# Two stacked attention layers on eight cores: where layer 1's inverse sums and output projections stand in the order of work, and how its last outputs are formed

## The chip, the cores and the metric
The kernel runs on one Trainium2 chip (trn2), on all 8 of its cores. Each core computes one batch element of 1024 tokens by 128 features, and the cores exchange nothing. The metric is the device time of the slowest core in microseconds (us).

## The reference
Two layers of four-headed attention (head size 32) under an adjacency mask. Layer 0 clips its scores, sets the masked ones to -10, and has a layer norm with gamma and beta inside; layer 1 masks with minus infinity. Around each layer stands a residual and a layer norm. Cut to what matters here, with x the output of layer 0's stage:

```python
scores = einsum('bhnd,bhmd->bhnm', q, k) / sqrt(HD)
scores = where(adj == 0, -inf, scores)
attn = softmax(scores, axis=-1)
out = einsum('bhnm,bhmd->bhnd', attn, v)         # context, by token and head
out = out @ wo.T + bo
x = layernorm(x + out)                           # (x - mean) / sqrt(var + 1e-5)
```

## The kernel before
Every engine has its own program, written out by hand, and they meet in counting semaphores. Tokens come in eight tiles of 128. A *unit* is one head of one query tile (1024 keys), so layer 1 has 32 units; a *group* g (the loop variable `g`) is a pair of units, 2g and 2g+1, so a query tile is two groups.

**A group in layer 1.** TensorE scores the pair into four PSUM banks, 0 to 3 (`score1`). VectorE adds the mask, takes the maximum and writes to one of four `stage` buffers (`mask_max`, L662), once per unit. ScalarE exponentiates the unit in place and sums each row (`exp1`). One group later TensorE transposes each unit in two halves (`turn`, L385; fills named `W{u}.0` and `W{u}.1`), and ScalarE copies half 0 and VectorE half 1 into `ring` (`copy_turned`). Four groups behind a tile's first scores, `mix` (L402) multiplies the turned tile with V, half a tile per group, into bank 6 (MIX1), where the four tiles of one half of the tokens lie side by side; the last tile goes to bank 0 (LAST). So TensorE's order in a group is: scores of g, turns of pair g-1, half a mix.

**Normalising.** The context comes out unnormalised and transposed. The inverse row sums are made per column group of `GROUPS` = tiles 0 to 3, 4 to 6, and 7: `invert` on VectorE, `spread_inverse` on GpSimd, `turn_inverse` on TensorE (L416, fills `R0`, `R1`, `R2`), `take_inverse` on ScalarE (L847), and `norm_context` on VectorE (L686), which multiplies. `project_out1` then projects (L336, fills `O1.0` to `O1.2`), `add_residual` (L599) adds x plus bias from `x_bo`, `take_stats` (L616) and `take_moments` (L624) take mean and variance, `deviation` on ScalarE (L855, L857) makes the reciprocal deviation, `normalise` (L649; `off_mean` and `over_deviation` on GpSimd for the first group) writes `y`, and SP stores it (L258).

**The turning banks.** Three banks, 5, 7 and 4 (`TURNS`), take the fills of `IN_TURN` by turns. `wait_bank` makes a fill wait until the fill three places earlier has been taken by its engine: ScalarE for `W.0` and `R`, VectorE for `W.1` and `O`. `BETWEEN` puts `R0` behind the four turned halves of group 9, `O1.0` behind those of group 11, `R1` behind those of group 15. So each of these three waits for the `W.1` three places back, a half that was filled in the same group and that VectorE copies only behind its two `mask_max` of that group. VectorE's program for group 12 is `mask_max(24)`, `mask_max(25)`, `add_residual(1, 0)`, then the copies.

**The tail.** Behind group 16's turns come the two halves of mix 6 and the first half of mix 7, then `project_out1(1)` for tiles 4 to 6, `R2`, the second half of mix 7, and `project_out1(2)`.

**Layer 0** already forms its later outputs as opened sums: `open_block` puts `x_bo` into a PSUM bank by a product with the identity (L343), `context_terms` (L350) adds the projection, and VectorE takes statistics out of the bank.

Of the kernel before, what the change touches and what calls it, by code (L numbers as in the profile page):

```python
# [12 lines left out]
P = 128  # L13
N = 1024
HALF = N // 2
T = N // P
# [6 lines left out]
UNITS = 32  # L23
# [12 lines left out]
GROUPS = ((0, HT), (HT, T - 1), (T - 1, T))  # L36
# [42 lines left out]


# [5 lines left out]
BETWEEN = {9: "R0", 11: "O1.0", 15: "R1"}  # L86
IN_TURN = ["Q1x.1", "Q1y.1"] + [name for g in range(1, PAIRS + 1) for name in turned_group(g) + [BETWEEN.get(g)] if name] + ["O1.1"]


def taker(name):  # L90
# [14 lines left out]
    + [(name, TURNS[n % 3], taker(name)) for n, name in enumerate(IN_TURN)]  # L105
    + [("R2", LAST + 1, "act"), ("O1.2", LAST + 2, "dve")]
# [23 lines left out]
def build(nc):  # L130
# [16 lines left out]
    with ExitStack() as ctx:  # L147
# [62 lines left out]
        def cols_of(tiles):  # L210
            return slice(tiles[0] % HT * P, ((tiles[1] - 1) % HT + 1) * P)

# [49 lines left out]
        def _(pe):  # L262
# [67 lines left out]
            def project_out(layer, part):  # L330

                name = f"O{layer}.{part}"
                tiles = tiles_of(layer, part)
                half = tiles[0] // HT
                for t in range(tiles[0] % HT, tiles[0] % HT + tiles[1] - tiles[0]):
                    mm = pe.matmul(bank_of(name)[:, t * P:(t + 1) * P], ctx_t[:, half, t * P:(t + 1) * P], w_t[f"O{layer}"],  # L336
                                   start=True, stop=True)
                mm.then_inc(filled, 1)

            def open_block(block):  # L340

                first, last = BLOCKS[block]
                pe.matmul(bank_of(f"O0.{block}")[:, 0:(last - first) * P], ident[:, :],  # L343
                          x_bo[:, first:last, :].rearrange("p t f -> p (t f)"), start=True, stop=False, skip_group_check=True)

            def context_terms(block, context, close):
                tiles = BLOCKS[block][1] - BLOCKS[block][0]
                for i in range(HT):
                    t = i % tiles
                    mm = pe.matmul(bank_of(f"O0.{block}")[:, t * P:(t + 1) * P], context[:, i * P:(i + 1) * P], w_t["O0"],  # L350
                                   start=False, stop=close and i == HT - 1, skip_group_check=True)
                if close:
                    mm.then_inc(filled, 1)
# [25 lines left out]
            def turn(u):  # L379
                pe.wait_ge(l1_exped, u + 1)  # L380
                for c in range(2):
                    name = f"W{u}.{c}"
                    wait_bank(name)
                    for t in range(HT):
                        mm = pe.transpose(bank_of(name)[:, t * P:(t + 1) * P],  # L385
                                          stage[:, u % STAGE, (HT * c + t) * P:(HT * c + t + 1) * P], ident[:, :])
                    mm.then_inc(filled, 1)

            def mix(qt, c):
                name = f"W{HEADS * qt + HEADS - 1}.{c}"  # L390
                pe.wait_ge(taken[taker(name)], taken_by(name))
                if c == 0:
                    if qt == 0:
                        pe.wait_ge(taken["dve"], taken_by("V1.1"))
                    if qt == HT:
                        pe.wait_ge(l1_normed, 1)
                    if qt == T - 1:
                        pe.wait_ge(l1_masked, UNITS)
                target = bank[:, MIX1 if qt < T - 1 else LAST, :]
                for kt in range(HT * c, HT * c + HT):  # L400
                    for h in range(HEADS):
                        mm = pe.matmul(target[HD * h:HD * (h + 1), (qt % HT) * P:(qt % HT + 1) * P],  # L402
                                       v_tok[1][:, kt, HD * h:HD * (h + 1)],
                                       ring[:, (HEADS * qt + h) % RING1, kt * P:(kt + 1) * P],
                                       start=(kt == 0), stop=(kt == T - 1))
                if c:
                    mm.then_inc(l1_mixed, 1)

            def turn_inverse(group):
                name = f"R{group}"  # L410
                pe.wait_ge(l1_spread, group + 1)
                if group < 2:
                    wait_bank(name)
                tiles = GROUPS[group]
                for t in range(tiles[0] % HT, tiles[0] % HT + tiles[1] - tiles[0]):
                    mm = pe.transpose(bank_of(name)[:, t * P:(t + 1) * P], norm_row[:, 0, t * P:(t + 1) * P], ident[:, :])  # L416
                mm.then_inc(filled, 1)

            def project_out1(group):
                if group < 2:  # L420
                    wait_bank(f"O1.{group}")
                pe.wait_ge(l1_normed, group + 1)
                project_out(1, group)
# [36 lines left out]
            open_block(1)  # L460
            pe.wait_ge(l0_added, added_by(11))
            context_terms(1, ctx_t[:, 1, :], True)
# [4 lines left out]
            open_block(2)  # L467
            pe.wait_ge(l0_added, added_by(13))
            context_terms(2, parts[:, 0, :], True)
# [5 lines left out]
            open_block(3)  # L475
            context_terms(3, parts[:, 2, :], False)
            pe.wait_ge(l0_scaled, PAIRS)
            context_terms(3, parts[:, 3, :], True)
# [22 lines left out]
            for g in range(PAIRS + 2):  # L501
                if g < PAIRS:
                    if g:
                        pe.wait_ge(l1_masked, 2 * g)
                    if g == T:
                        pe.wait_ge(taken["act"], taken_by("Q1y.1"))
                    score1(g)
                if 1 <= g <= PAIRS:
                    turn(2 * g - 2)
                    turn(2 * g - 1)  # L510
# [5 lines left out]
                if g == 9:  # L516
                    turn_inverse(0)
                if g == 11:
                    project_out1(0)
                if g == 15:  # L520
                    turn_inverse(1)
                if g >= 3:
                    mix((g - 3) // 2, (g - 3) % 2)
            project_out1(1)
            turn_inverse(2)
            mix(T - 1, 1)
            project_out1(2)

        @block.vector
        def _(dve):  # L530
# [71 lines left out]
            def take_stats(layer, part, which, tiles):  # L602
                n = norm_at(layer, part, which)

                banked = layer == 0 and part > 0 and which == 0
                if banked:
                    dve.wait_ge(filled, filled_by(f"O0.{part}"))
# [6 lines left out]
                for t in range(*tiles):  # L614
                    i = t - tiles_of(layer, part)[0]
                    dve.bn_stats(stats[:, n, i, :], bank_of(f"O0.{part}")[:, i * P:(i + 1) * P] if banked else y[:, t, :])\  # L616
# [27 lines left out]
            def normalise(layer, part):  # L644
                n = norm_at(layer, part, 1 if layer == 0 else 0)
                dve.wait_ge(rstd_made, n + 1)
                target = y if layer else x_tok
                for i, t in enumerate(range(*tiles_of(layer, part))):
                    op = dve.tensor_scalar(target[:, t, :], y[:, t, :], moments[:, n, i, 0:1], rstd[:, n, i:i + 1],  # L649
# [32 lines left out]
            def norm_context(group):  # L682
# [3 lines left out]
                dve.tensor_tensor(ctx_t[:, tiles[0] // HT, cols_of(tiles)], bank[:, LAST if group == 2 else MIX1, cols_of(tiles)],  # L686
# [65 lines left out]
            for g in range(PAIRS + 1):  # L752
                if g < PAIRS:
                    mask_max(2 * g)
                    mask_max(2 * g + 1)
                if g == 0:
                    take_v("V1.1")
                if g == 12:
                    add_residual(1, 0)
# [9 lines left out]
                if g in (13, 14):  # L769
                    take_stats(1, 0, 0, (2 * g - 26, 2 * g - 24))  # L770
                if g == 14:
                    invert(1)
                if g == 15:
                    take_moments(1, 0, 0)
# [12 lines left out]
        @block.scalar  # L787
        def _(act):
# [52 lines left out]
            def take_inverse(group):  # L841
                name = f"R{group}"
                act.wait_ge(filled, filled_by(name))
                if group == 1:
                    act.wait_ge(l1_normed, 1)
                cols = cols_of(GROUPS[group])
                act.activation(norm_row[:, 1, cols], bank_of(name)[:, cols], ACT.Copy).then_inc(taken["act"], 1)  # L847
# [39 lines left out]
            for g in range(PAIRS + 1):  # L887
                if g:
# [8 lines left out]
                if g == 9:  # L897
                    take_inverse(0)
                if g == 15:
                    take_inverse(1)  # L900
            deviation(8)
            take_inverse(2)
            deviation(9)
            deviation(10)

        @block.gpsimd
        def _(pool):
# [58 lines left out]
            def spread_inverse(group):  # L966
                pool.wait_ge(l1_recip, 2 * group + 2)
                if group == 1:
# [38 lines left out]
            spread_inverse(2)  # L1007

# [36 lines left out]
```

## Time and profile before

| | before |
|---|---|
| median of 2 runs | 168.82 us (167.97 to 169.67) |
| profiled execution, its time | 167.54 us |
| profiled execution, span of the slowest core (core 2) | 165.7 us |
| spans of the eight cores | 162.0 to 165.7 us |
| mean granted TensorE clock per core | 0.978 (core 2) to 0.993 (core 3) |
| busy in core 2: TensorE, VectorE, ScalarE, GpSimd | 145.0, 133.0, 118.0, 37.6 us |

The span runs from a core's first to its last instruction. The profiled execution's own time is 1.84 us above it. Busy time says how long an engine worked, not whether something waited for it; the timeline of one engine gives for each piece of work the idle time before it and who ended it, and the table of stretches gives the busy time of every engine between two moments. A piece "x16" is a run of 16 instructions; pieces overlap a little, as matmuls are pipelined. A product of 32-bit operands is recorded as two instructions, a transpose as one.

### The profile page before, as it was taken

The page shows a single profiled execution, that of the slowest core. Times are in us where ns is not written, and L with a number is a line of the kernel's source. Part 1 is how long each engine was busy: PE and PEld are TensorE (multiplying, and loading weights), DVE is VectorE, ACT ScalarE, POOL GpSimd, SP SyncE. Part 2 cuts the span into 40 slices and gives each one's busy share as a digit, 9 for nine tenths or more (in the row PEclk, how much of TensorE's full clock was granted, in tenths as well). Part 3 has the DMA queues.
Part 4 walks back from the last instruction along what each step waited for, and adds up shares of the span by engine and source line. Part 5 has one row for each costly group of instructions (what it writes and reads, how often), then busy time and mean ns, then how long its engine had stood idle before and what let it go on. Part 6 is the DMA issues. An engine that isn't in the chain of part 4 may idle for free. (4 is left out here: it accounts for less than half of the span.)

```text
span 165.7 us, 4146 instructions; the slowest of 8 cores (162.0 to 165.7 us)
## 1 busy us (share of the span) xinstructions
PE 145.0 (88%) x1676; PEld 83.2 (50%) x1676; DVE 133.0 (80%) x252; ACT 118.0 (71%) x197; POOL 37.6 (23%) x41
## 2 busy tenths in 40 slices
PE   7759999999998998998898999999699649996970
PEld 2316222232444445775445677666476525665850
DVE  1255999999999999778689989898949482999463
ACT  3135699999979999636399988888848616788511
POOL 4500005567544966402000000000200000001320
PEclk9987999999999999999999999999999996999999
DMA  4899858059980000000000000000000000000022
GB/s 101 175 160 160 116 154 152 0 70 119 159 171 0 4 0 4 0 0 0 4 2 0 4 0 4 2 0 4 0 4 0 0 0 4 0 6 0 6 63 63
DMA packets 5715, 7.08 MB, mean 43 GB/s; under 512 B 192, under 2 KB 4288, under 8 KB 5696
## 3 DMA queue, kind: packets, MB, share of 16 engines
q0 software_dynamic: 3152, 4.19, 18.2%
q1 hardware_dynamic: 2544, 2.62, 6.1%
q8 instruction: 13, 0.21, 0.6%
q14 instruction: 6, 0.05, 0.1%
HBM read 10.49 MB, written 0.52 MB: 66 GB/s over the span
## 5 line engine op out<-in xcount | busy, mean ns | idle before, releaser
L662 DVE CUSTOM_DVE_ANT_0 stage<-bank,bias_mask 128x1024 f32<-128x1024 f32 x32 | 37.9, 1222 | 12.2 <-issue 8.8
L829 ACT ACTIVATE stage<-stage,row_max 128x1024 f32<-128x1024 f32 x32 | 36.3, 1139 | 2.7 <-DVE row_max L662 2.7
L808 ACT ACTIVATE ring<-stage 128x1024 f32<-128x1024 f32 x32 | 32.5, 1047 | 7.2 <-DVE stage L575 6.6
L385 PEld LDWEIGHTS bank<-ident,stage 128*128 128x128 f32 x256 | 27.4, 141 | 16.6 <-ACT stage L829 9.7
L385 PE MATMUL bank<-ident,stage 128*128 128x128 f32 x256 | 33.0, 279 | 2.4 <-DVE y L599 2.3
L839 ACT ACTIVATE ring<-bank 128x512 f32<-128x512 f32 x32 | 19.1, 597 | 17.0 <-PE bank L385 17.0
L672 DVE COPY ring<-bank 128x512 f32<-128x512 f32 x32 | 20.7, 684 | 2.7 <-PE bank L385 2.7
L575 DVE SCALAR_TENSOR_TENSOR stage<-bank,clip_mask 128x1024 f32<-128x1024 f32 x16 | 18.9, 1218 | 3.5 <-PE bank L286 3.5
L286 PE MATMUL bank<-q_t,k_t 32*128 32x128 f32 (+2 forms) x256 | 19.3, 417 | 1.6 <-DVE q_t L695 0.9
L369 PE MATMUL bank<-k1x_t,q1x_t 32*128 32x512 f32 x64 | 19.0, 670 | 1.3 <-ACT k1y_t L794 0.8
L931 POOL TENSOR_TENSOR ctx_t<-ctx_t,scaled 128x512 f32<-128x512 f32 x10 | 12.9, 1286 | 30.8 <-DVE scaled L592 30.8
L369 PE MATMUL bank<-k1y_t,q1y_t 32*128 32x512 f32 x64 | 19.0, 671 | 0.0
L575 DVE SCALAR_TENSOR_TENSOR stage<-bank,late_mask 128x1024 f32<-128x1024 f32 x16 | 18.7, 1210 | 0.0
L325 PE MATMUL bank<-ring,v_tok 128*32 128x128 f32 (+2 forms) x256 | 17.0, 382 | 1.9 <-DVE scaled L592 1.0
L973 POOL TENSOR_TENSOR norm_row<-inv_sum,ones 128x512 f32<-128x512 f32 (+2 forms) x3 | 2.3, 756 | 70.0 <-DVE inv_sum L679 70.0
L402 PE MATMUL bank<-ring,v_tok 128*32 128x128 f32 x512 | 17.7, 282 | 0.0
L310 PE MATMUL bank<-ring,ones 128*32 128x512 f32 x128 | 17.0, 603 | 0.0
L286 PEld LDWEIGHTS bank<-q_t,k_t 32*128 32x128 f32 x256 | 9.6, 188 | 12.6 <-DVE stage L575 9.8
L402 PEld LDWEIGHTS bank<-ring,v_tok 128*32 128x32 f32 x512 | 13.5, 112 | 2.5 <-issue 2.2
L325 PEld LDWEIGHTS bank<-ring,v_tok 128*32 128x32 f32 x256 | 6.8, 109 | 13.1 <-DVE scaled L592 7.8
L814 ACT ACTIVATE norm_row<-bank 128x512 f32<-128x512 f32 x16 | 9.4, 585 | 1.9 <-PE bank L310 1.8
L818 ACT ACTIVATE norm_row<-norm_row 128x512 f32<-128x512 f32 x16 | 10.1, 630 | 0.5
(91 smaller groups left out, 152.4 us busy)
## 6 DMA issues: line engine op xcount, KB each, us to landing
bias_mask<-adj POOLq DMA_DIRECT2D x1, 2048.0 KB, 17.5
clip_mask<-adj_t POOLq DMA_DIRECT2D x1, 1024.0 KB, 15.8
c_in<-pack_c SPq DMA_DIRECT2D x1, 704.0 KB, 7.6
clip_mask<-adj_t POOLq DMA_DIRECT2D x2, 256.0 KB, 7.2
clip_mask<-adj_t POOLq DMA_DIRECT2D x1, 512.0 KB, 11.2
x_tok<-x SPq DMA_DIRECT2D x1, 512.0 KB, 5.4
b_in<-pack_b SPq DMA_DIRECT2D x1, 448.0 KB, 6.8
a_in<-pack_a SPq DMA_DIRECT2D x1, 387.0 KB, 3.0
```

Of the source, the lines that this page charges most:

```text
L286: mm = pe.matmul(bank[:, 2 * slot0(2 * g + h // 2) + h % 2, i * cols:(i + 1) * cols], k0_t[rows, (kt + i) * P:(kt + i + 1) * P], q0_t[rows ...
L310: mm = pe.matmul(bank[HD * h:HD * (h + 1), SUMS, :], ones[:, :], ring[:, (2 * p + h // 2) % RING0, (h % 2) * HALF:(h % 2 + 1) * HALF], sta ...
L325: mm = pe.matmul(bank[HD * h:HD * (h + 1), MIX0, i * cols:(i + 1) * cols], v_tok[0][:, kt + i, HD * h:HD * (h + 1)], ring[:, (2 * p + h // ...
L369: mm = pe.matmul(bank[:, 2 * i + c, :], q1_t[w][rows, qt * P:(qt + 1) * P], k1_t[w][rows, :], start=True, stop=True)
L385: mm = pe.transpose(bank_of(name)[:, t * P:(t + 1) * P], stage[:, u % STAGE, (HT * c + t) * P:(HT * c + t + 1) * P], ident[:, :])
L402: mm = pe.matmul(target[HD * h:HD * (h + 1), (qt % HT) * P:(qt % HT + 1) * P], v_tok[1][:, kt, HD * h:HD * (h + 1)], ring[:, (HEADS * qt + ...
L575: dve.scalar_tensor_tensor(out=stage[:, u % STAGE, :].rearrange("p (h n) -> p h n", h=2), in0=bank[:, 2 * slot0(u):2 * slot0(u) + 2, :], s ...
L662: dve.tensor_tensor_reduce(out=stage[:, u % STAGE, :], in0=bank[:, 2 * (u % 2):2 * (u % 2) + 2, :].rearrange("p h n -> p (h n)"), in1=bias ...
L672: dve.tensor_copy(ring[:, u % RING1, HALF:N], bank_of(name)).then_inc(taken["dve"], 1)
L808: act.activation(ring[:, u % RING0, :], stage[:, u % STAGE, :], ACT.Exp, scale=EXP_SCALE0).then_inc(l0_exped, 1)
L829: act.activation(stage[:, u % STAGE, :], stage[:, u % STAGE, :], ACT.Exp, bias=row_max[:, u:u + 1], scale=-1.0, accum_out=row_sum[:, u:u + ...
L839: act.activation(ring[:, u % RING1, 0:HALF], bank_of(name), ACT.Copy).then_inc(taken["act"], 1)
```

## The change
Layer 1 alone is touched, apart from the helpers that both layers use.

`GROUPS` becomes tiles 0 to 3, 4 and 5, 6, and 7, as layer 0's `BLOCKS` are. `FIRST` takes the place of `BETWEEN`: `R0`, `O1.0` and `R1` stand right behind the scores of groups 10, 12 and 14 and ahead of the turned halves of the group, so the fill three places back is one of the group before. The other engines follow: ScalarE takes R0 and R1 ahead of its copies of groups 10 and 14, and R2 ahead of those of group 16; VectorE adds the first residual between the two `mask_max` of group 12, inverts group 1 in group 12 and group 2 in group 14, and normalises context group 1 in group 14; the statistics of the first output move from groups 13 and 14 to 12 and 13, its moments from 15 to 13, and `deviation(8)` from behind the loop to the end of group 13.

In the tail, the second half of mix 6 and `R2` (into the free quarter of bank 6) come ahead of the last turns, and `W31.1` goes to bank 3. The outputs of groups 1, 2 and 3 are opened sums in banks 1, 2 and 5: `open_sum` adds `x_bo`, `context_terms` the projection; `add_residual` is gone for them, `take_stats` and `normalise` read PSUM. SP makes four stores in place of three.

```diff
-GROUPS = ((0, HT), (HT, T - 1), (T - 1, T))
+GROUPS = ((0, HT), (HT, 6), (6, 7), (7, T))
-BETWEEN = {9: "R0", 11: "O1.0", 15: "R1"}
-IN_TURN = ["Q1x.1", "Q1y.1"] + [name for g in range(1, PAIRS + 1) for name in turned_group(g) + [BETWEEN.get(g)] if name] + ["O1.1"]
+FIRST = {10: "R0", 12: "O1.0", 14: "R1"}
+IN_TURN = ["Q1x.1", "Q1y.1"] + [name for g in range(1, PAIRS + 1) for name in [FIRST.get(g)] + turned_group(g) if name]
+LAST_TURNED = IN_TURN.pop()
+IN_TURN.append("R3")
...
+            def project_later(group):
+                if group < 3:
+                    pe.wait_ge(l1_masked, UNITS + 1 - 2 // group)
+                else:
+                    pe.wait_ge(taken["dve"], taken_by(f"W{UNITS - 2}.1"))
+                pe.wait_ge(inputs_biased, 6)
+                open_sum(1, group)
+                pe.wait_ge(l1_normed, group + 1)
+                context_terms(1, group, ctx_t[:, 1, cols_of(GROUPS[group])], True)
...
+                if g == 10:
+                    turn_inverse(0)
+                if g == 12:
+                    wait_bank("O1.0")
+                    pe.wait_ge(l1_normed, 1)
+                    project_out(1, 0)
+                if g == 14:
+                    turn_inverse(1)
+                turn(2 * g - 2)
+                turn(2 * g - 1)
                 if g >= 3:
                     mix((g - 3) // 2, (g - 3) % 2)
-            project_out1(1)
+            mix(6, 1)
             turn_inverse(2)
+            turn(UNITS - 2)
+            turn(UNITS - 1)
+            project_later(1)
+            turn_inverse(3)
+            mix(T - 1, 0)
             mix(T - 1, 1)
-            project_out1(2)
+            project_later(2)
+            project_later(3)
...
-                    op = dve.tensor_scalar(target[:, t, :], y[:, t, :], moments[:, n, i, 0:1], rstd[:, n, i:i + 1],
+                    target, source = (y[:, t, :], bank_of(f"O1.{part}")[:, i * P:(i + 1) * P]) if layer else (x_tok[:, t, :], y[:, t, :])
+                    op = dve.tensor_scalar(target, source, moments[:, n, i, 0:1], rstd[:, n, i:i + 1],
...
-            for g in range(PAIRS + 1):
-                if g < PAIRS:
-                    mask_max(2 * g)
-                    mask_max(2 * g + 1)
+            for g in range(PAIRS):
+                mask_max(2 * g)
+                if g == 12:
+                    add_residual(1, 0)
+                mask_max(2 * g + 1)
...
-            norm_context(1)
-            invert(2)
-            add_residual(1, 1)
-            take_stats(1, 1, 0, tiles_of(1, 1))
+            invert(3)
+            norm_context(2)
+            copy_turned(UNITS - 2)
+            copy_turned(UNITS - 1)
+            take_stats(1, 1, 0, GROUPS[1])
             take_moments(1, 1, 0)
-            norm_context(2)
             normalise(1, 1)
-            add_residual(1, 2)
-            take_stats(1, 2, 0, tiles_of(1, 2))
-            take_moments(1, 2, 0)
-            normalise(1, 2)
+            norm_context(3)
+            for group in (2, 3):
+                take_stats(1, group, 0, GROUPS[group])
+                take_moments(1, group, 0)
+            for group in (2, 3):
+                normalise(1, group)
...
             for g in range(PAIRS + 1):
+                if g in (10, 14, PAIRS):
+                    take_inverse((10, 14, PAIRS).index(g))
                 if g:
                     copy_turned(2 * g - 2)
...
+                if g == 13:
+                    deviation(8)
```

## Rows read from the trace of the kernel before

**Rows 1.** The page: engine busy time, and granted TensorE clock in forty slices.
```profile
PE 145.0 (88%) x1676; PEld 83.2 (50%) x1676; DVE 133.0 (80%) x252; ACT 118.0 (71%) x197; POOL 37.6 (23%) x41
...
PEclk9987999999999999999999999999999996999999
```

**Rows 2.** Stretches of layer 1, core 2: window, length, busy per engine, clock.
```profile
111.23:115.24 4.01, 4.01 (x60) 2.83 (x56) 3.48 (x7) 3.45 (x7) 0.00 (x0) 1.00 0.02 4
115.24:121.45 6.21, 4.64 (x64) 3.25 (x61) 5.06 (x11) 5.42 (x11) 1.04 (x1) 1.00 0.00 0
...
125.47:131.97 6.50, 5.17 (x68) 3.80 (x64) 4.95 (x9) 4.93 (x10) 0.00 (x0) 1.00 0.00 0
131.97:139.00 7.03, 4.77 (x60) 3.25 (x56) 4.27 (x7) 2.53 (x5) 0.00 (x0) 0.91 0.01 2
139.00:144.00 5.00, 5.00 (x60) 3.08 (x56) 2.84 (x5) 2.89 (x5) 0.00 (x0) 0.79 0.00 0
...
148.02:154.15 6.13, 4.54 (x64) 3.15 (x60) 5.37 (x16) 5.31 (x11) 1.47 (x2) 1.00 0.00 0
154.15:165.70 11.55, 6.36 (x125) 5.31 (x121) 5.79 (x20) 2.86 (x9) 1.84 (x3) 0.97 0.17 48
```

**Rows 3.** Timeline of TensorE, core 2: start, duration, work, [idle before, releaser].
```profile
119.88 0.63 PE L416 MATMUL bank<-ident,norm_row 128*128 128x128 f32 x4 [1.57 <-DVE ring L672]
...
129.87 1.16 PE L336 MATMUL bank<-c_in,ctx_t 128*128 128x128 f32 x8 [1.33 <-DVE ring L672]
...
136.40 1.07 PE L385 MATMUL bank<-ident,stage 128*128 128x128 f32 x8 [2.26 <-DVE y L599]
137.40 1.68 PE L402 MATMUL bank<-ring,v_tok 128*32 128x128 f32 x32
...
152.69 0.52 PE L416 MATMUL bank<-ident,norm_row 128*128 128x128 f32 x3 [1.59 <-DVE ring L672]
```

**Rows 4.** Timeline of VectorE, core 2, same columns.
```profile
119.05 1.28 DVE L672 COPY ring<-bank 128x512 f32<-128x512 f32 x2
...
133.28 1.23 DVE L662 CUSTOM_DVE_ANT_0 stage<-bank,bias_mask 128x1024 f32<-128x1024 f32 x1 [2.86 <-issue]
...
135.57 0.69 DVE L599 TENSOR_TENSOR y<-bank,x_bo 128x512 f32<-128x512 f32 x1
...
153.06 0.37 DVE L624 BATCH_NORM_AGGREGATE moments<-stats 128x2 f32<-128x6 f32 x4
```

**Rows 5.** Timeline of TensorE, core 3, around the same wait.
```profile
134.32 1.06 PE L385 MATMUL bank<-ident,stage 128*128 128x128 f32 x8 [2.26 <-DVE y L599]
...
140.34 0.70 PE L369 MATMUL bank<-k1x_t,q1x_t 32*128 32x512 f32 x2
```

**Rows 6.** Timeline of all engines, core 2, the tail.
```profile
158.94 1.08 PE L402 MATMUL bank<-ring,v_tok 128*32 128x128 f32 x32
...
160.48 0.26 DVE L686 TENSOR_TENSOR ctx_t<-bank,norm_row 128x128 f32<-128x128 f32 x1
...
160.79 0.49 PE L336 MATMUL bank<-c_in,ctx_t 128*128 128x128 f32 x2 [0.77 <-DVE ctx_t L686]
...
161.93 0.28 DVE L599 TENSOR_TENSOR y<-bank,x_bo 128x128 f32<-128x128 f32 x1
162.25 0.29 DVE L616 BATCH_NORM_STATS2 stats<-y 128x6 f32<-128x128 f32 x1
...
162.80 0.29 ACT L855 ACTIVATE rstd<-moments,eps_col 128x1 f32<-128x1 f32 x1 [1.67 <-DVE moments L624]
...
163.36 0.35 DVE L649 TENSOR_SCALAR y<-y,moments,rstd 128x128 f32<-128x128 f32 x1 [0.60 <-ACT rstd L857]
```

**Rows 7.** Line 616: count, duration ns min/median/max, first and last start.
```profile
L616 DVE BATCH_NORM_STATS2 stats<-bank x4: 267/290/300, 66.3 to 74.6; 128x6 f32<-128x128 f32 x4
```

**Rows 8.** Timeline of TensorE, core 2, layer 0's opened sum.
```profile
64.68 0.70 PE L343 MATMUL bank<-x_bo,ident 128*128 128x256 f32 x2
65.21 1.05 PE L350 MATMUL bank<-b_in,ctx_t 128*128 128x128 f32 x8
```

More of the change, by code:

```diff
@@ L211, in cols_of, with inverse_at @@
             return slice(tiles[0] % HT * P, ((tiles[1] - 1) % HT + 1) * P)
+        def inverse_at(group):
+            return cols_of(((0, HT), (0, 2), (3, HT), (3, HT))[group])
         def norm_at(layer, part, which):
@@ L332, in project_out, with open_sum, context_terms @@
                 name = f"O{layer}.{part}"
[L333 to L336, printed above, removed]
+                for t in range(HT):
+                    mm = pe.matmul(bank_of(name)[:, t * P:(t + 1) * P], ctx_t[:, 0, t * P:(t + 1) * P], w_t[f"O{layer}"],
                                    start=True, stop=True)
                 mm.then_inc(filled, 1)
-            def open_block(block):
-                first, last = BLOCKS[block]
-                pe.matmul(bank_of(f"O0.{block}")[:, 0:(last - first) * P], ident[:, :],
+            def open_sum(layer, part):
+                first, last = tiles_of(layer, part)
+                pe.matmul(bank_of(f"O{layer}.{part}")[:, 0:(last - first) * P], ident[:, :],
                           x_bo[:, first:last, :].rearrange("p t f -> p (t f)"), start=True, stop=False, skip_group_check=True)
[L346 to L351, printed above, removed]
+            def context_terms(layer, part, context, close):
+                first, last = tiles_of(layer, part)
+                terms = HT if layer == 0 else last - first
+                for i in range(terms):
+                    t = i % (last - first)
+                    mm = pe.matmul(bank_of(f"O{layer}.{part}")[:, t * P:(t + 1) * P], context[:, i * P:(i + 1) * P],
+                                   w_t[f"O{layer}"], start=False, stop=close and i == terms - 1, skip_group_check=True)
                 if close:
@@ L466, in _ @@
             pe.wait_ge(l0_clipped, 31)
-            open_block(2)
+            open_sum(0, 2)
             pe.wait_ge(l0_added, added_by(13))
-            context_terms(2, parts[:, 0, :], True)
+            context_terms(0, 2, parts[:, 0, :], True)
             mix0(15)
@@ L474, in _ @@
             pe.wait_ge(l0_clipped, UNITS)
-            open_block(3)
-            context_terms(3, parts[:, 2, :], False)
+            open_sum(0, 3)
+            context_terms(0, 3, parts[:, 2, :], False)
             pe.wait_ge(l0_scaled, PAIRS)
-            context_terms(3, parts[:, 3, :], True)
+            context_terms(0, 3, parts[:, 3, :], True)
             pe.wait_ge(taken["act"], taken_by("T1.0"))
@@ L500, in _ @@
             pe.wait_ge(taken["act"], taken_by("K1y.b"))
-            for g in range(PAIRS + 2):
-                if g < PAIRS:
[L503 to L510, printed above, removed]
+            for g in range(PAIRS):
+                if g:
+                    pe.wait_ge(l1_masked, 2 * g)
+                if g == T:
+                    pe.wait_ge(taken["act"], taken_by("Q1y.1"))
+                score1(g)
                 if g == 0:
@@ L603, in take_stats @@
                 n = norm_at(layer, part, which)
-                banked = layer == 0 and part > 0 and which == 0
+                banked = part > 0 and which == 0
                 if banked:
-                    dve.wait_ge(filled, filled_by(f"O0.{part}"))
+                    dve.wait_ge(filled, filled_by(f"O{layer}.{part}"))
                 elif which == 0:
@@ L615, in take_stats @@
                     i = t - tiles_of(layer, part)[0]
-                    dve.bn_stats(stats[:, n, i, :], bank_of(f"O0.{part}")[:, i * P:(i + 1) * P] if banked else y[:, t, :])\
+                    dve.bn_stats(stats[:, n, i, :], bank_of(f"O{layer}.{part}")[:, i * P:(i + 1) * P] if banked else y[:, t, :])\
                        .then_inc(stats_made, 1)
@@ L685, in norm_context @@
                 dve.wait_ge(taken["act"], taken_by(f"R{group}"))
-                dve.tensor_tensor(ctx_t[:, tiles[0] // HT, cols_of(tiles)], bank[:, LAST if group == 2 else MIX1, cols_of(tiles)],
+                dve.tensor_tensor(ctx_t[:, tiles[0] // HT, cols_of(tiles)], bank[:, LAST if group == 3 else MIX1, cols_of(tiles)],
                                   norm_row[:, 1, cols_of(tiles)], ALU.mult).then_inc(l1_normed, 1)
@@ L843, in take_inverse @@
                 act.wait_ge(filled, filled_by(name))
-                if group == 1:
+                if group:
                     act.wait_ge(l1_normed, 1)
-                cols = cols_of(GROUPS[group])
-                act.activation(norm_row[:, 1, cols], bank_of(name)[:, cols], ACT.Copy).then_inc(taken["act"], 1)
+                act.activation(norm_row[:, 1, cols_of(GROUPS[group])], bank_of(name)[:, inverse_at(group)], ACT.Copy).then_inc(taken["act"], 1)
             def deviation(n):
@@ L896, in _ @@
                         take_queries(f"Q1{w}.1", q1_t[w][:, HALF:N])
[L897 to L902, printed above, removed]
+                if g == 13:
+                    deviation(8)
             deviation(9)
+            take_inverse(3)
             deviation(10)
+            deviation(11)
         @block.gpsimd
@@ L967, in spread_inverse @@
                 pool.wait_ge(l1_recip, 2 * group + 2)
-                if group == 1:
+                if group:
                     pool.wait_ge(filled, filled_by("R0"))
```

55 lines of the change are left out of this document (29 added, 26 removed).

## The prediction

> **What bounds the kernel now.** I read the page first. TensorE is busy 145.0 of 165.7 us, and its granted clock is at full level but for the start and one slice, the 34th of forty, which stands at 6 tenths [rows 1]. An average of 88% over a whole kernel decides nothing, so I then cut layer 1 into stretches from one group's scores to the next [rows 2]. The undisturbed group takes 4.01 us with TensorE busy for 4.01 of them, VectorE for 3.48 and ScalarE for 3.45: there TensorE is the bound. From its own parts a group is 1.07 us of scores, 1.93 of turns and 1.01 of half a mix. What exceeds 4.01 is what an edit of the order can win: group 9 takes 6.21 (2.20 too much), group 11 6.50 (2.49), group 12 7.03 (3.02), group 13 5.00 (0.99), group 15 6.13 (2.12). Together 10.82 us [rows 2].
>
> The timeline of TensorE says what these are [rows 3]. Group 9: 1.57 us idle until VectorE's ring copy, then R0 for 0.63; sum 2.20. Group 11: 1.33 idle, then O1.0 for 1.16; sum 2.49. Group 15: 1.59 idle, then R1 for 0.52; sum 2.11. Group 12: 2.26 idle until the residual add has emptied O1.0's bank. And in groups 12 and 13 the mix takes 1.68 where the mix of the tail takes 1.08 [rows 3, 6]: the clock had fallen to its lower level, 1.2 GHz of 2.4, right behind that idle time. The mean clock of the stretches is 0.91 and 0.79 [rows 2]. Core 3 had the same 2.26 us of idle time and did not fall. From the end of that wait to group 14's scores it took 134.32 to 140.34, 6.02 us; core 2 took 136.40 to 144.00, 7.60. So the fall cost core 2 1.58 us [rows 2, 3, 5].
>
> The reason for the idle time is VectorE's order. Group 12's scores start at 131.97, its first mask at 133.28, 1.31 later, and its second ends 2.29 behind that start, when the add begins at 135.57 [rows 4]. A fill that needs a half from the same group must wait until about 3.6 plus a copy of 0.60 (two take 1.20 start to start; the row's 1.28 has the overlap in it [rows 4]) from the scores' start, while TensorE reaches it after 1.07 + 1.93 = 3.00.
>
> **The change, part by part.** I lay TensorE's order out anew from group 9's scores at 115.24 [rows 2]. Successive pieces overlap by 0.07 (the mix lasts 1.08 and occupies 1.01), so an operation that finds its operands ready costs its row less 0.07.
>
> Group 9 loses R0 and its wait: 4.01, next scores at 119.25. They wait for the masks of group 9. In the trace these end as the ring copies start, at 119.05 plus the maximum's readout of about 0.08 [rows 4], so just in time.
>
> Group 10 gains R0, 0.63 - 0.07 = 0.56 [rows 3]. The bank it needs was copied by VectorE by 119.65, and TensorE gets there at 120.32. W19.0 waits for ScalarE to take R0. ScalarE has nothing else then, takes an estimated 0.6, and is done near 121.7, against 121.85 on TensorE: no wait. Group 11's scores come at 123.82, group 12's at 127.83. Saved here: 2.20 - 0.56 = 1.64.
>
> Group 12 gains O1.0 for 1.16 - 0.07 = 1.09. The wait moves to W23.0, the fill three places behind it, which waits for the add; queued behind it are W23.1, the half mix and group 13's scores. TensorE is there at 127.83 + 1.07 + 1.09 + 0.97 = 130.96. VectorE starts its first mask at 129.14, ends it half of 2.29 later at 130.29, and adds for 0.69 [rows 4], so until 130.98. I take 0.08 of wait. The bounds are nothing and 1.2, if the second mask still came first. Group 12 costs 1.17 extra, and group 13's scores come at 133.01. What goes: 2.49 + 3.02 + 0.99 = 6.50, so 5.33 is saved, of which 1.58 is the clock.
>
> Groups 13 and 14: VectorE gets more. Group 13's masks start at 134.32 and end at 136.61. Then come two copies (1.20), two statistics (an estimated 0.5) and four moments (0.37 [rows 4]): 138.7. ScalarE stands in `deviation(8)` for these moments, with R1's copy queued behind. The deviation takes 0.56 (162.80 to 163.36 [rows 6]), R1's copy an estimated 0.4: 139.7. TensorE starts group 14 at 137.02, scores until 138.09, turns R1's two tiles in an estimated 0.31 (0.52 for three tiles, less the overlap, by two thirds [rows 3]), two halves until 139.36, and reaches W27.0, which needs R1's bank: wait 0.35. W27.1 waits another 0.06 for ScalarE's W26.0. So 0.31 + 0.41 = 0.72 to 0.8 in place of 2.12; saved 1.36. Bounds of the wait: nothing, and 1.5 if VectorE is late by a mask. Group 15's scores come at 141.80, the end of its mix at 145.82, where before it was 154.15 [rows 2]: 8.33 earlier.
>
> The tail. TensorE: second half of mix 6 1.01, R2 0.20, last turns 1.93, the opened sum of two tiles 0.53 (64.68 to 65.21 [rows 8]), its two terms 0.54 (half of 1.05), R3 0.20, both halves of mix 7 2.02 plus 0.07 to its end. That is 152.3. On the way nothing is late by these times: ScalarE has exponentiated unit 31 by 147.4 against its turn at 148.0, VectorE has copied W31.1 by 149.9 against its mix at 151.2. From the end of the last mix: context product 0.26 and 0.05 of handing over (160.48 to 160.79 [rows 6]); the terms of group 2, whose opening waits for nothing, are behind TensorE by then. The opening of group 3, 0.23 to 0.32 by half of the 0.53, and its terms, 0.49 [rows 6], end some 1.15 behind the mix. Then statistics to normalise start 1.11 (162.25 to 163.36) and 0.35 for the last tile [rows 6]. In between ScalarE serves two deviations, but the first lies earlier. Sum 2.6 to 2.7. Before, from the mix's end at 160.02 to 163.71 it was 3.69 [rows 6]: the product waited 0.46 for group 1's moments, group 1 was normalised ahead of the add, and the add itself was 0.28. New last operation: 152.3 + 2.7 = 155.0 against 163.71, so the tail gives 0.4 beyond the 8.33. The end of the span lies 1.99 behind it in both, since the last store is the same 64 KB tile.
>
> Statistics and normalise now read PSUM. The row for a statistic from a bank is 0.290, the one from `y` on the path is 0.29 [rows 6, 7], so I add nothing; the upper bound, the row's maximum of 0.300 [rows 7], is 0.01 for each. The Trainium skill, "VectorE: DVE Perf Modes", section on the TRN2 errata, gives a fixed part of 120 cycles from PSUM and 58 from SBUF, at 0.96 GHz 65 ns apart. By that the two such reads on the path would add 0.13 us; the trace's rows for statistics do not show it.
>
> **The sum.** 1.64 + 5.33 + 1.36 + 0.4 = 8.7 us off a span of 165.7: 157.0. The profiled execution took 167.54, which becomes 158.8, a ratio of 0.948. The median of the runs is 168.82, and by the same ratio it becomes 160.0.
>
> **The rivals.**
> *A, the waits come back inside groups 12 to 14.* VectorE's work there is masks 2.29 and copies 1.20 per group, plus the add 0.61, two inversions, four statistics, moments and a context product, about 13.5 us against 14.0 on TensorE. For it speaks that small margin and the chain of W27.0 through three engines; against it, that scores ask only for masks, not for what follows them. If both waits stand at their upper bounds, 1.1 + 1.1 = 2.2 are lost: 162.2.
> *B, the clock falls once more.* Core 2 fell behind its wait of 2.26 us and core 3, with the same wait, did not, so one fall is a matter of chance; it costs 1.58 [rows 2, 3, 5]. Against it: the longest wait I expect is 0.35, and the waits of 1.57 and 1.33 did not bring it down (1.00 in both stretches [rows 2]). Time 161.6.
> *C, the change does not do what it says:* the fills still wait for VectorE's copies of the same group, for another condition that I read wrongly. Then only the clock's 1.58 or the tail's 0.4 comes: 167 to 168.
> *D, slower.* One mechanism: the last six groups run at the lower clock because the new, shorter waits recur at each of groups 10, 12 and 14. A group's mix was 1.68 in place of 1.08 in a stretch that was only partly low [rows 3, 6]; at half the clock TensorE's 4.01 become 8.0. 8.7 us are used up after 2.2 such groups, and 2% more, 3.4 us, takes three. All six would cost 24 and give 184. Against it: no stretch of the loop before was low for more than one group and a half [rows 2].
>
> **How the numbers follow.** Forecast 0.73, A 0.12, B 0.09, C 0.04, D 0.02. About 2% is what a measurement of this kernel can tell from no change. The forecast, A and B lie all below 165.4 and make up 0.94; C is within 2%, D above: faster 0.94, same 0.04, slower 0.02. The predicted time is the forecast's, 160.0. Low end: no wait in groups 12 and 14 (0.5), and a slowest core without core 2's early loss of about 1.2 (its clock is at 8 and 7 tenths in two early slices [rows 1]; cores' spans begin at 162.0): 158.3, taken to 157.8. High end: A and B together would be 163.8; I take 163.4.
>
> **What would show it right or wrong.** Right: group starts 4.0 us apart for groups 9, 11 and 13, 4.6 for 10, 5.2 for 12, 4.8 for 14; no TensorE idle time over 0.5 in the loop; the 34th slice at full clock; O1.0 in front of W22.0. Wrong: an idle time ended by the residual add of a microsecond or more, one ended by ScalarE's R1 of more than 0.5, a low slice where there was none, or more than 3.0 us from the last mix's end to the last normalise.

## The result and the profile after

The changed kernel takes 160.09 us in the median of 11 runs (158.24 to 161.34), the kernel before 168.62 in 10. The ratio is 0.953, with a 95% interval of 0.947 to 0.960. The profiled execution took 159.1 us, with a span of 157.3 us on core 5, against 167.54 and 165.7. Ratios, here and below, leave out executions in the slower state into which single executions of most kernels here fall (up to 179.74 us), with the cores of one die at a lower granted clock.

The page of the changed kernel, as in [rows 1]:

```profile
PE 143.6 (91%) x1682; PEld 83.1 (53%) x1682; DVE 133.0 (85%) x253; ACT 118.3 (75%) x200; POOL 37.8 (24%) x42
...
PEclk9996999999999999999999999999999999999999
```

TensorE's busy share rises from 88 to 91%, VectorE's from 80 to 85%, with nearly the same busy times: waiting went, not work. The low slice in layer 1 is gone; one early slice of core 5 is at 6 tenths. The stretches from one group's scores to the next, groups 9 to 15, and the rest of the span (columns as in [rows 2]):

```profile
116.41:120.42 4.01, 4.01 (x60) 2.83 (x56) 3.98 (x10) 3.45 (x7) 1.04 (x1) 1.00 0.00 0
120.42:124.94 4.52, 4.52 (x65) 3.27 (x61) 4.30 (x8) 3.91 (x8) 0.00 (x0) 1.00 0.02 4
124.94:128.95 4.01, 4.01 (x61) 2.83 (x57) 3.77 (x7) 3.48 (x7) 0.00 (x0) 1.00 0.00 0
128.95:134.24 5.29, 5.11 (x69) 3.77 (x65) 4.76 (x9) 3.42 (x7) 0.00 (x0) 1.00 0.01 3
134.24:138.25 4.01, 4.01 (x60) 2.83 (x56) 3.66 (x10) 3.48 (x7) 0.61 (x1) 1.00 0.01 2
138.25:142.82 4.57, 4.40 (x63) 3.06 (x59) 4.54 (x14) 4.08 (x10) 2.08 (x2) 1.00 0.02 5
142.82:146.83 4.01, 4.01 (x65) 3.03 (x65) 3.85 (x9) 3.48 (x7) 0.40 (x1) 1.00 0.23 65
146.83:157.30 10.47, 6.91 (x132) 6.10 (x123) 6.10 (x20) 4.42 (x14) 0.40 (x1) 1.00 0.09 27
```

Before, groups 9 to 15 took 6.21, 4.02, 6.50, 7.03, 5.00, 4.02 and 6.13 on core 2 (the two of 4.02 are groups 10 and 14, between the windows of [rows 2]); now 4.01, 4.52, 4.01, 5.29, 4.01, 4.57 and 4.01. TensorE's operations that stand between the groups' own work, and every idle time of it from group 9 to the end that has a releaser (timeline of TensorE, core 5):

```profile
121.50 0.66 PE L434 MATMUL bank<-ident,norm_row 128*128 128x128 f32 x4
...
130.02 1.16 PE L344 MATMUL bank<-c_in,ctx_t 128*128 128x128 f32 x8
...
132.23 1.06 PE L398 MATMUL bank<-ident,stage 128*128 128x128 f32 x8 [0.18 <-DVE y L630]
...
139.33 0.44 PE L434 MATMUL bank<-ident,norm_row 128*128 128x128 f32 x2
...
140.81 1.07 PE L398 MATMUL bank<-ident,stage 128*128 128x128 f32 x8 [0.17 <-ACT norm_row L882]
```

R0 (121.50), O1.0 (130.02) and R1 (139.33) run without idle time ahead of them. Of the waits of 1.57, 1.33, 2.26 and 1.59 us [rows 3] two of under 0.2 are left: W23.0 for the residual add and W27.0 for ScalarE's copy of R1.

**The measure used from here on.** Spans cannot be compared directly, since the cores come to layer 1 at different times: group 9's scores start at 115.24 on core 2 before and at 116.41 on core 5 after. I therefore take for every core the time from group 9's scores to the end of the last instruction of VectorE. Over the cores and executions of a kernel it repeats within 0.02 us where no clock fell, and within 0.04 us over the seven cores before whose clock did:

| kernel | group 9's scores to the last operation, us |
|---|---|
| before, seven cores whose clock fell | 48.44 to 48.48 |
| before, core 3, whose clock did not fall | 46.88 |
| changed, all eight cores | 38.89 or 38.90 |

Core 2 before to core 5 after: 163.71 - 115.24 = 48.47 and 155.30 - 116.41 = 38.89, so 9.58 us gained, of which 1.57 is the clock. From this gain alone the ratio would be an estimated 0.943 (9.58 of 168.62), below the 0.953 of the whole times. The end of the span shows 8.4, because this execution's slowest core was 1.17 us later at group 9.

The tail (timeline of TensorE, core 5; the mix at 145.82 is the last of the loop and the one behind it in one piece):

```profile
145.82 1.95 PE L417 MATMUL bank<-ring,v_tok 128*32 128x128 f32 x64
147.70 0.33 PE L434 MATMUL bank<-ident,norm_row 128*128 128x128 f32 x1
147.87 1.91 PE L398 MATMUL bank<-ident,stage 128*128 128x128 f32 x16
149.62 0.60 PE L351 MATMUL bank<-x_bo,ident 128*128 128x256 f32 x2
150.05 0.61 PE L360 MATMUL bank<-c_in,ctx_t 128*128 128x128 f32 x4
150.49 0.27 PE L434 MATMUL bank<-ident,norm_row 128*128 128x128 f32 x1
150.70 1.95 PE L417 MATMUL bank<-ring,v_tok 128*32 128x128 f32 x64
152.58 0.49 PE L351 MATMUL bank<-x_bo,ident 128*128 128x128 f32 x2
...
153.35 0.39 PE L360 MATMUL bank<-c_in,ctx_t 128*128 128x128 f32 x2
```

I put the end of the loop's last mix at 146.83, 4.01 behind group 15's scores as in every undisturbed group. From there to the last operation's end at 155.30 it takes 8.47 us, where it was 154.15 to 163.71, 9.56 [rows 2, 6]. So the tail gives 1.09 and the loop 8.49. VectorE's rows for the two edits of its order, in group 12 and at the end:

```profile
130.25 1.22 DVE L693 CUSTOM_DVE_ANT_0 stage<-bank,bias_mask 128x1024 f32<-128x1024 f32 x1 [0.53 <-issue]
...
131.40 0.69 DVE L630 TENSOR_TENSOR y<-bank,x_bo 128x512 f32<-128x512 f32 x1
132.00 1.21 DVE L693 CUSTOM_DVE_ANT_0 stage<-bank,bias_mask 128x1024 f32<-128x1024 f32 x1
...
152.72 0.29 DVE L717 TENSOR_TENSOR ctx_t<-bank,norm_row 128x128 f32<-128x128 f32 x1
...
153.78 0.30 DVE L647 BATCH_NORM_STATS2 stats<-bank 128x6 f32<-128x128 f32 x1
...
154.44 0.86 DVE L680 TENSOR_SCALAR y<-bank,moments,rstd 128x128 f32<-128x128 f32 x2
```

The add at 131.40 stands between the masks. At the end the last statistics start at 153.78, 0.04 behind the end of the last product (153.35 plus 0.39), but VectorE has been busy with group 2 up to that moment too. The rows there (timeline of all engines, core 5):

```profile
153.33 0.30 DVE L647 BATCH_NORM_STATS2 stats<-bank 128x6 f32<-128x128 f32 x1 [0.32 <-PE bank L360]
...
153.88 0.29 ACT L890 ACTIVATE rstd<-moments,eps_col 128x1 f32<-128x1 f32 x1 [1.67 <-DVE moments L655]
154.11 0.18 DVE L655 BATCH_NORM_AGGREGATE moments<-stats 128x2 f32<-128x6 f32 x1
154.21 0.20 ACT L892 ACTIVATE rstd<-rstd 128x1 f32<-128x1 f32 x1
```

Group 3's own moments end at 154.29, group 2's deviation on ScalarE at 154.41, and group 3's deviation follows both. The chain that ended last, as the profile gives it, runs over group 2: its statistics at 153.33, its deviation, then group 3's deviation queued behind. So two chains, one over each group, end within about 0.1 us of each other, and there is a queue on ScalarE.

### The profile page after: what moved, and what is told of

It is laid out like the page before. It is cut to its first block and busy times, and to the rows that moved or that the text cites. A ratio compares the mean times of both kernels' runs of the same rounds, so it can differ in the third digit from the quotient of the medians.

```text
span 157.3 us, 4172 instructions; the slowest of 8 cores (154.0 to 157.3 us)
## 1 busy us (share of the span) xinstructions
PE 143.6 (91%) x1682; PEld 83.1 (53%) x1682; DVE 133.0 (85%) x253; ACT 118.3 (75%) x200; POOL 37.8 (24%) x42
## 5 line engine op out<-in xcount | busy, mean ns | idle before, releaser
L379 PE MATMUL bank<-k1x_t,q1x_t 32*128 32x512 f32 x64 | 18.0, 639 | 1.3 <-ACT k1y_t L829 0.8
L379 PE MATMUL bank<-k1y_t,q1y_t 32*128 32x512 f32 x64 | 18.0, 640 | 0.0
L417 PE MATMUL bank<-ring,v_tok 128*32 128x128 f32 x512 | 16.9, 275 | 0.0
L1009 POOL TENSOR_TENSOR norm_row<-inv_sum,ones 128x128 f32<-128x128 f32 (+2 forms) x4 | 2.5, 612 | 59.9 <-DVE inv_sum L710 59.9
```

What stands on the lines that cost most here:

```text
L379: mm = pe.matmul(bank[:, 2 * i + c, :], q1_t[w][rows, qt * P:(qt + 1) * P], k1_t[w][rows, :], start=True, stop=True)
```

## The experiments

**All three places undone, the new tail kept.** TensorE has R0, O1.0 and R1 behind the turned halves of groups 9, 11 and 13, ScalarE takes R0 and R1 there, and the residual add stands behind both masks again (excerpt):

```diff
-FIRST = {10: "R0", 12: "O1.0", 14: "R1"}
+BEHIND = {9: "R0", 11: "O1.0", 13: "R1"}
...
                 mask_max(2 * g)
-                if g == 12:
-                    add_residual(1, 0)
                 mask_max(2 * g + 1)
+                if g == 12:
+                    add_residual(1, 0)
```

> The changed kernel with R0, O1.0 and R1 moved back behind the turned halves of groups 9, 11 and 13, and the first residual behind both masks of group 12; its four groups and opened sums in the tail stay. Theory (the places in the loop are the gain): TensorE idles again, about 1.6 before R0, 1.3 before O1.0, 2.3 until the residual add and 1.6 before R1, most cores fall to the lower clock behind the 2.3, and from group 9's scores to the end of group 15's mix it takes about 38.9 us as before. Only the tail's gain of about 1.1 is left: 0.993 of the kernel before. Rival (the new tail is the main gain): most of the 8.5 us stays, 0.95 to 0.96.

Measured: 0.983 (0.975 to 0.992), lower than the 0.993 that I expected. Idle times of TensorE on core 3:

```profile
117.74 0.63 PE L434 MATMUL bank<-ident,norm_row 128*128 128x128 f32 x4 [1.57 <-DVE ring L703]
...
127.73 1.16 PE L344 MATMUL bank<-c_in,ctx_t 128*128 128x128 f32 x8 [1.33 <-DVE ring L703]
...
134.26 1.06 PE L398 MATMUL bank<-ident,stage 128*128 128x128 f32 x8 [2.27 <-DVE y L630]
...
140.60 0.41 PE L434 MATMUL bank<-ident,norm_row 128*128 128x128 f32 x2 [1.26 <-DVE ring L703]
```

All four waits are back. The measure is 46.82 to 46.97 us on the six cores whose clock fell and 45.36 on cores 3 and 7, whose did not. Against 48.45 and 46.88 before, 1.5 us are left, so the places, with the add's and with the fall of the clock, carry 8.0 of the 9.55, and the rival falls. I expected 1.1 to be left. The other 0.4 is R1: for two tiles in place of three, and in group 13 in place of 15, 1.26 + 0.41 us, where it was 1.59 + 0.52 [rows 3]. 1.5 us would make a ratio of 0.991; what brings the whole times down to 0.983 is not shown.

**R0 alone behind group 9** (excerpt; ScalarE takes it there).

```diff
-FIRST = {10: "R0", 12: "O1.0", 14: "R1"}
+FIRST = {12: "O1.0", 14: "R1"}
+BEHIND = {9: "R0"}
```

> The changed kernel with R0 alone behind the turned halves of group 9 again. Theory: 1.57 us idle until VectorE's copy and 0.63 of R0 in group 9, none in group 10: groups 9 and 10 take 6.2 and 4.0 in place of 4.0 and 4.5, and from group 9's scores to the last operation it takes 40.6 us in place of 38.90. Rival (the later groups have slack that takes the delay up, since VectorE runs nearly full there): less than 1.0 us is lost.

Measured, in one execution: groups 9 and 10 take 6.21 and 4.01, all later groups what they take in the changed kernel, and the measure is 40.58 to 40.60 on all eight cores, 1.70 longer. The row:

```profile
118.51 0.63 PE L435 MATMUL bank<-ident,norm_row 128*128 128x128 f32 x4 [1.57 <-DVE ring L704]
```

Nothing later takes the delay up. No clock falls behind this wait.

**The residual add behind both masks.**

```diff
                 mask_max(2 * g)
-                if g == 12:
-                    add_residual(1, 0)
                 mask_max(2 * g + 1)
+                if g == 12:
+                    add_residual(1, 0)
```

> The changed kernel with one move: the first residual stands behind both masks of group 12 again, not between them. Theory (VectorE's mask is what TensorE waits for in front of W23.0): the idle time there becomes 1.15 to 1.35 in place of 0.18, group 12 takes 6.3 to 6.5 in place of 5.29, no core's clock falls, and from group 9's scores to the last operation it takes about 40.0 us in place of 38.90. Rival (the gain of group 12 came from O1.0's place alone): the 38.90 stays.

Measured, in one execution: group 12 takes 6.43 to 6.44, the measure is 40.03 to 40.05, 1.15 longer.

```profile
130.31 1.07 PE L398 MATMUL bank<-ident,stage 128*128 128x128 f32 x8 [1.33 <-DVE y L630]
...
138.89 1.06 PE L398 MATMUL bank<-ident,stage 128*128 128x128 f32 x8 [0.17 <-ACT norm_row L882]
```

The wait of 1.33 stands exactly where 0.18 was, in front of W23.0. So the place of O1.0 and the place of the add are two separate gains. Groups 11 to 13 took 18.53 before; with O1.0's new place alone they take 4.01 + 6.44 + 4.01 = 14.46, 4.07 less, the clock's 1.57 included; the add's place gives the other 1.15.

**TensorE kept busy in the kernel before.** The wait itself stays; 36 products of zeros (`FILLER`) run in it:

```diff
+                    if name == "W23.0":
+                        for _ in range(FILLER):
+                            pe.matmul(bank[:, MIX1, HALF - P:HALF], zeros[:, 0:P], zeros[:, 0:P],
+                                      start=False, stop=False, skip_group_check=True)
                     wait_bank(name)
```

> The kernel before, with 36 products of zeros into an unused quarter of bank 6 put into TensorE's wait in front of W23.0 (about 2 us of work in 2.26 us of idle time); nothing that is used changes. Theory (the idle time lets the clock fall, and the fall costs 1.58 us): no core falls in groups 12 and 13, group 13's scores come 5.4 us behind the wait's end of group 12's half mix order as on core 3 (6.4 from group 12's scores to group 13's, 4.0 from 13 to 14), the time falls by about 1.6 us, to 0.990. Rival (the fall has another cause, or core 2's loss is not on the path of the slowest core): the low slice stays, or it goes and the time stays within 0.3%.

Measured: 0.981 (0.973 to 0.989). The 1.6 us expected would make 0.990, just outside; what the rest is, is not shown. The measure tells what layer 1 gives. TensorE of core 3, group 12:

```profile
131.78 2.17 PE L386 MATMUL bank<-zeros 128*128 128x128 bf16 x36
134.12 1.09 PE L390 MATMUL bank<-ident,stage 128*128 128x128 f32 x8 [0.17 <-DVE y L604]
...
136.15 0.70 PE L370 MATMUL bank<-k1x_t,q1x_t 32*128 32x512 f32 x2
```

The fillers run for 2.17 us and 0.17 of idle time is left. No core falls in layer 1: group 12 takes 6.37 and group 13 4.01 on all eight, and the measure is 46.82 to 46.84, where seven of eight cores before had 48.44 to 48.48. That is 1.6 us as expected, and the rival is out: the idle time lets the clock fall. The Trainium skill, "TensorE: Matmul & The Clock Gate", Part 1, puts it so: "the default state is throttled, and activity releases the throttle". Useless activity serves as well here. With the wait of 2.26 as it was, 13 of 16 cores fell (the kernel before and the first experiment's); with 1.57 as the longest (R0's experiment) none of 8, with 1.33 (the add's) none of 8, and here, with 1.60 as the longest, none of 8.

**The later outputs summed by VectorE again**, with four groups:

```diff
-                pe.wait_ge(inputs_biased, 6)
-                open_sum(1, group)
                 pe.wait_ge(l1_normed, group + 1)
-                context_terms(1, group, ctx_t[:, 1, cols_of(GROUPS[group])], True)
+                context = ctx_t[:, 1, cols_of(GROUPS[group])]
+                for t in range(GROUPS[group][1] - GROUPS[group][0]):
+                    mm = pe.matmul(bank_of(f"O1.{group}")[:, t * P:(t + 1) * P], context[:, t * P:(t + 1) * P],
+                                   w_t["O1"], start=True, stop=True)
...
+            add_residual(1, 1)
             take_stats(1, 1, 0, GROUPS[1])
...
+                add_residual(1, group)
                 take_stats(1, group, 0, GROUPS[group])
```

> The changed kernel, but the outputs of groups 1, 2 and 3 are projected alone and VectorE adds x and the bias and takes statistics and normalises from y, as before; four groups stay. Theory (the opened sums shift work from VectorE to a TensorE that is busy throughout the tail, and gain nothing clear): TensorE's last mix ends 0.4 earlier, the chain behind it is some 0.8 longer; the end moves by +0.2 to +0.5 us, 0.955 of the kernel before. Rival (the opened sums make the tail's gain): +1.1 us or more, 0.96.

Measured: the measure is 39.05 to 39.07, 0.16 longer than with opened sums and just below the 0.2 to 0.5 expected. The last mix ends 0.44 earlier (35.80 against 36.24 behind group 9's scores), and the chain behind it takes 3.25 in place of 2.65. TensorE waits for VectorE there:

```profile
149.77 0.46 PE L454 MATMUL bank<-c_in,ctx_t 128*128 128x128 f32 x2 [0.56 <-DVE ctx_t L726]
```

So opening the sums is worth 0.16 us of the 9.55, the difference of 0.60 saved behind the last mix and 0.44 spent ahead of it. Its ratio of 0.938 (0.927 to 0.949) lies below the changed kernel's, although each core is slower in layer 1; what differs is the part ahead of it.

**A lighter tail.** Group 1's sum is left to VectorE and its normalising to GpSimd, and `deviation(8)` goes behind ScalarE's copies of group 14:

```diff
+OPENED = (2, 3)
...
+            add_residual(1, 1)
             take_stats(1, 1, 0, GROUPS[1])
             take_moments(1, 1, 0)
-            normalise(1, 1)
             norm_context(3)
...
             spread_inverse(3)
+            pool.tensor_tensor(second, second, spread_pair(moments[:, n, 0:2, 0]), ALU.subtract)
+            pool.tensor_tensor(second, second, spread_pair(rstd[:, n, 0:2]), ALU.mult)
```

> The changed kernel with three edits: group 1's output is projected alone, VectorE adds x and the bias and GpSimd, idle there, subtracts the mean and multiplies by the reciprocal deviation; VectorE so makes the last context product without group 1's normalising ahead of it; and ScalarE's deviation of the first output goes behind its copies of group 14, so that R1 is taken 0.5 us sooner. Theory (the tail is bound by TensorE, then by the chain behind the last mix): TensorE saves the 0.43 us of the opened sum of group 1, the wait of 0.17 in group 14 goes; 0.5 to 0.7 us earlier than the changed kernel, 0.950 of the kernel before. Rival (GpSimd beside VectorE slows the chain, or its products of about 0.6 us each make the second store late): no gain or a loss of up to 0.5 us, 0.953 to 0.957.

Measured: 0.948 (0.941 to 0.955), and the measure is 38.15 or 38.16 on all cores, 0.74 shorter than the changed kernel: 0.34 in group 14 (4.23 us), 0.40 behind the loop. All 0.74 lies ahead of the last mix's end, which comes 35.50 behind group 9's scores in place of 36.24; from there to the last operation it takes 2.66 as against 2.65. So the time behind the loop is that of the opening left out; taking the normalising from VectorE made the last stretch no shorter. The tail on core 0:

```profile
146.53 0.27 PE L435 MATMUL bank<-ident,norm_row 128*128 128x128 f32 x1
...
146.73 1.95 PE L418 MATMUL bank<-ring,v_tok 128*32 128x128 f32 x64
...
148.19 0.61 POOL L1061 TENSOR_TENSOR y<-y,moments 128x256 f32<-128x256 f32 x1 [2.54 <-DVE moments L664]
...
148.94 0.29 DVE L726 TENSOR_TENSOR ctx_t<-bank,norm_row 128x128 f32<-128x128 f32 x1 [0.83 <-ACT norm_row L891]
148.94 0.61 POOL L1064 TENSOR_TENSOR y<-y,rstd 128x256 f32<-128x256 f32 x1
...
150.48 0.86 DVE L689 TENSOR_SCALAR y<-bank,moments,rstd 128x128 f32<-128x128 f32 x2
```

GpSimd's two passes (148.19 and 148.94, 0.61 each) lie beside the last mix and the context product. Of all kernels run this has the shortest layer 1. In the time of the slowest core 0.74 us does not show:

```profile
core 0: 153.3 us, clock 1.000
core 1: 157.5 us, clock 0.978
```

Core 1 came to group 0's scores at 81.76 us, at a mean clock of 0.978, and core 0 at 77.60. So the two were run once more, side by side:

> The changed kernel itself, on the same chip as the lighter tail. Theory: 38.90 us from group 9's scores to the last operation on every core, in this run too; 0.953 of the kernel before, and what differs between executions lies ahead of group 0's scores, which came anywhere from 76.3 to 81.8 us in the profiles so far.

> The kernel of the lighter tail once more, beside the changed kernel. Theory: 38.16 us from group 9's scores to the last operation, 0.74 below the changed kernel, which is 0.45% of the time and below what the runs of the slowest core can tell; the ratios of the two to the kernel before differ by 0.005, inside their intervals. Rival: the ratio of this kernel lies above that of the changed one by more than their intervals.

Measured: 38.88 to 38.90 and again 38.15 or 38.16 us. The changed kernel's ratio was 0.941 (0.930 to 0.952). The lighter kernel's six executions took 155.34 to 176.67 us, and this comparison gave no ratio for it, so in whole times the two stay open; in layer 1 the difference is the same 0.74 on all eight cores, twice.

## Why the prediction was right, and where it was off

The forecast was 160.0 us and a ratio of 0.948; measured were 160.09 and 0.953 (0.947 to 0.960). By its own steps:

- *What bounds the loop, and what each wait was.* Held. Undoing the places brings back 1.57, 1.33, 2.27 and 1.26.
- *R0:* 0.56 on TensorE, 1.64 saved. Measured 4.52 for group 10, so 0.51, and 1.70 saved, the same by the experiment.
- *O1.0 and the add:* 1.17 extra, 5.33 saved. Measured 1.28 extra in group 12; groups 11 to 13 went from 18.53 to 13.31, 5.22 saved. The wait in front of W23.0 was 0.18, not 0.08. The bound for the second mask coming first, 1.2, was measured as 1.33.
- *The clock:* 1.58 of that. 48.45 - 46.88 = 1.57, and 1.6 by the fillers.
- *R1:* 0.72 to 0.8 extra. Measured 0.56, with a wait of 0.17 where 0.41 stood. ScalarE finished R1's copy at 140.67, 2.42 behind group 14's scores, as against the 2.7 forecast: the moments ended 0.1 sooner, the deviation held ScalarE for 0.44 (139.86 to 140.30) in place of the 0.56 that I had taken from the way to the normalising behind it, and W27.1 had no wait of its own.
- *The tail:* 0.4 forecast, 1.09 measured. This is the mis-sized term. From the loop's last mix to the end of the last one I had 6.50; the rows give 152.65 - 146.83 = 5.82. I took each operation at its step inside a group: half a mix 1.01, the turns 1.93. Two half mixes with nothing in between take 1.88 from their start to the next operation's and not 2.02 (145.82 to 147.70, 150.70 to 152.58), the turns between R2 and the opened sum 1.75, the opening 0.43 and its terms 0.44 in place of 0.53 and 0.54. The sign for it stood before, in the 1.95 that the two half mixes of the old tail took. The length of the chain behind the last mix was right: 2.65 against 2.6 to 2.7, and 1.11 from the last statistics' start to the last tile's, as forecast. That of ScalarE's two deviations "the first lies earlier" was half so: it starts at 153.88, but still runs when group 3's moments are there at 154.29, so the two chains come out nearly level.
- *Reading PSUM costs nothing more.* Wrong for half of it. A statistic takes 0.296 us from a bank against 0.276 from `y` (medians). The normalising tile, on line 680:

```profile
L680 DVE TENSOR_SCALAR x_tok<-y,moments,rstd x4: 337/344/346, 73.3 to 78.4; 128x128 f32<-128x128 f32 x4
L680 DVE TENSOR_SCALAR y<-bank,moments,rstd x4: 404/410/411, 152.1 to 154.9; 128x128 f32<-128x128 f32 x4
```

The tile out of a bank takes 0.410 us against 0.344 out of `y`, 0.066 more. I had rows for statistics alone and carried them over to another instruction. One such tile is on the path. The Trainium skill, "VectorE: DVE Perf Modes", section on the TRN2 errata, gives 120 fixed cycles from PSUM against 58 from SBUF, an estimated 0.065 us at its 0.96 GHz. The trace agrees with that for this instruction (0.066) and not for the statistics (0.020).

The sum of the steps was 8.7; the measure gives 9.58 on the two slowest cores. It came out at 8.4 of the span because the slowest core of the profiled execution had lost 1.17 us more ahead of group 9. So that 160.0 met 160.09 is in part luck: the gain in layer 1 was forecast about 0.9 us too small, most of that in the tail, and this was offset by the 1.17 that the later start of the slowest core took away in the profiled execution. The ratio moves as much by itself: the changed kernel gave 0.953 here and 0.941 in the comparison with the lighter tail. None of the rivals took place: VectorE did not become the bound (A), no core fell in layer 1 (B, D), and the waits did go (C).

## What to carry to other kernels

- A bank or buffer rotation by position makes an inserted operation wait for whatever stands one turn back. Ask which engine empties that one and in which round. An operation put ahead of a round's fills rather than behind them waited for the round before. Three such places, with the move of the add, gave 8.0 us of 168 here, 1.6 of it by the clock.
- An inserted operation has a second wait, the one of the fill that inherits its bank: placing the taker ahead of the engine's other long instruction was worth 1.15 us by itself.
- Compare variants by a stretch of the trace that starts and ends on the same instructions, core by core. It told 0.16 us apart, where the slowest core's time varied by more than 2 us.

## What was not expected

- The cores come to layer 1 anywhere from 76.2 to 81.8 us in these profiles, with the same program. In the changed kernel the two latest cores have the lowest mean clocks:

```profile
core 1: 154.0 us, clock 0.995
core 2: 154.3 us, clock 0.999
...
core 4: 156.6 us, clock 0.987
core 5: 157.3 us, clock 0.989
```

Cores 4 and 5 reached group 0's scores at 80.13 and 80.84 us, core 1 at 77.45, and each of the two has a slice at 6 tenths early on. What starts these falls in layer 0's time was not tried.
- After the same wait of 2.26 us three of 16 cores kept their clock. A fall cost 1.57 us in the kernel before and 1.46 to 1.61 in the first experiment, wherever in groups 12 and 13 the slow stretch lay.
- Once the waits were gone, nothing downstream gave the time back: what a group lost or won in each experiment appeared at the end within 0.03 us.
